# Casting the output-projection and feed-forward weights to bf16 scratch in DRAM during the attention phase

## The chip, the cores and the metric

The kernel runs on the eight cores of one Trainium2 chip. Each core takes one of the eight batch entries and runs the same program on it; the cores do not talk to each other. The metric is the device time in microseconds (us) of the slowest core.

## What is computed

Each core has x of 2048 tokens by 2048 features. The reference, cut to what matters:

```python
q1,k1,q2,k2,v = (heads(x @ w.T) for w in (q1_w,k1_w,q2_w,k2_w,v_w))   # 16 heads of 128
a = softmax(q1 @ k1.T / sqrt(128)) - lam * softmax(q2 @ k2.T / sqrt(128))
x = layernorm(x + merge(a @ v) @ o_w.T)
scale = max(absmax(x, row), 1e-7) / 127;  q = int8(clip(round(x / scale), -128, 127))
f = float16((q @ weight.T) * scale * w_scale + bias)          # weight is int8
x = layernorm(x + f)
```

Three weights matter here. `wqkv` is the per-head weight of the projections, float32. `wo` is o_w transposed, 2048 by 2048 in float32 (16 MB). `wffn` is the feed-forward weight transposed, 2048 by 2048 in int8 (4 MB). All matmuls run in bf16.

## The kernel before, in words

The program has three phases, each a block with one instruction list per engine: TensorE, VectorE, ScalarE, GpSimd and SyncE. Engines meet only through semaphores, and each engine carries out its list strictly in order, so an instruction that waits holds up all that stand behind it. At a change of block all engines meet.

**Attention** (the block `blk`). GpSimd loads x transposed into `xTb`, then the weights of head after head into the two halves of `wq` (L158), 2.5 MB in bf16 each; these DMAs cast from float32 on the way. Heads 0 and 1 are loaded as soon as the queue allows, head h from 2 on once the projections of head h-2 are done. For each head TensorE projects v (16 tiles, L194) and q1, k1, q2, k2 (16 tiles, L206) into the two PSUM tiles psA and psB in turn, and VectorE empties each tile by a cast (`vv`, `q`, `k`). TensorE runs at most two tiles ahead of VectorE (semaphore sPD). Then come four groups of 512 query tokens: TensorE forms scores (L224), ScalarE exponentiates them into `pb` (L260), TensorE adds up the values in pO (L238) and the row sums in pS (L242). At a group's end ScalarE copies pO to `oc` (L268) and VectorE copies pS to `sc_`. One group later VectorE divides: `divide(g2)` has two reciprocals, two products and a sum into `oout`, which has two halves used in turn. SyncE writes each group's `oout` to the DRAM scratch `osc` in four DMAs of 32 KB, one after the other (L169). `divide(g2)` begins by waiting, for g2 of 2 and more, until the four writes of group g2-2 have landed, since it overwrites that half:

```python
ve.wait_ge(sOC2, g2 + 1)
if g2 >= 2:
    ve.wait_ge(sODMA, 64 * (g2 - 1))
ve.reciprocal(r1_sb[:], sc_sb[:, b2:b2 + 512])
```

VectorE's list in the last group of a head reads: `divide` of the group before, wait for TensorE's row sums, copy to `sc_`; and then the first casts of the next head's projections. `divide(2)` therefore stands at the end of head 0, ahead of every cast of head 1.

**Output projection and first layer norm** (`blk2`). GpSimd loads `wo` into `woS` in 16 chunks of 128 rows, cast to bf16 on the way, up to four in flight (L394). SyncE reads `osc` back into `ocol`, four DMAs of 128 KB for each of 16 token tiles, one after the other (L373), then x into `xin` (L380). TensorE multiplies (L428) into pattnL and pattnH; the first token tile waits chunk by chunk for both `woS` and `ocol`. VectorE adds x (`zz`), does the layer norm and the quantization; ScalarE sums, TensorE transposes the quantized rows and ScalarE copies them into `qT`.

**Feed-forward and second layer norm** (`blk3`). SyncE loads `wffn` in 16 int8 chunks of 256 KB into the two halves of `wf8` (L560), one after the other; ScalarE casts each into the bf16 tile `wf_sb` (called wfb in the trace, L588); TensorE starts the first token tile chunk by chunk (L617). The loads wait until the first layer norm is through. SyncE then loads the layer-norm result into `yin` (L576) and writes the output (L568).

Of the kernel before, what the change touches and what calls it, by code (L numbers as in the profile page):

```python
# [9 lines left out]
BF16 = mybir.dt.bfloat16  # L10
F16 = mybir.dt.float16
I8 = mybir.dt.int8
# [4 lines left out]
D = 2048  # L17
S = 2048
H = 16
NC_ = 16  # L20
NT = 16
# [50 lines left out]
def build_program():  # L72
    nc = bass.Bass("TRN2", target_bir_lowering=False)
# [8 lines left out]
    lam_d = nc.dram_tensor("lam", [128, H], F32, kind="ExternalInput").ap()  # L82
    out_d = nc.dram_tensor("out", [S, D], F32, kind="ExternalOutput").ap()
    osc_d = nc.dram_tensor("osc", [NT, H, 128, 128], BF16).ap()
    ysc_d = nc.dram_tensor("ysc", [NT, 128, D], F16).ap()

    with ExitStack() as top:
# [6 lines left out]
        (sWQ, sXT, sPM, sPD, sS, sEXP, sPVD, sCB, sODMA, sAUX,  # L94
         sOI, sXI, sWO, sAR, sZD, sQ, sTR, sTRE, sYD, sYDMA,
         sVST, sSQT, sWF, sWC, sYI, sZ2, sPF, sOUTV, sOUT, sVS2, sSQ2, sID, sVC, sOC,
         sST, sYR, sAFF, sS2T, sAF2, sWO2, sWO3, sWO4, sTQ2, sTQ3, sOC2) = [
            E(nc.semaphore(n)) for n in (
                "sWQ", "sXT", "sPM", "sPD", "sS", "sEXP", "sPVD", "sCB",
                "sODMA", "sAUX", "sOI", "sXI", "sWO", "sAR", "sZD", "sQ",  # L100
                "sTR", "sTRE", "sYD", "sYDMA", "sVST", "sSQT", "sWF", "sWC",
                "sYI", "sZ2", "sPF", "sOUTV", "sOUT", "sVS2", "sSQ2", "sID", "sVC", "sOC",
                "sST", "sYR", "sAFF", "sS2T", "sAF2", "sWO2", "sWO3", "sWO4", "sTQ2", "sTQ3", "sOC2")]
        with nc.Block() as blk0:
            @blk0.gpsimd
            def _(g):
# [9 lines left out]
        with ExitStack() as phb:  # L116
# [14 lines left out]
            t1_sb = Eb(nc.sbuf_tensor("t1", [128, 512], F32))  # L131
            t2_sb = Eb(nc.sbuf_tensor("t2", [128, 512], F32))
            oout_sb = Eb(nc.sbuf_tensor("oout", [128, 1024], BF16))
            psA = Eb(nc.psum_tensor("psA", [128, 1024], F32))
            psB = Eb(nc.psum_tensor("psB", [128, 1024], F32))
            pO = Eb(nc.psum_tensor("pO", [128, 1024], F32))
# [12 lines left out]
            @blk.gpsimd  # L149
            def _(g):  # L150
                g.dma_start(
                    out=xT_sb[:].rearrange("p (c t) -> p c t", c=NC_), in_=xT_d.rearrange("(c p) t -> p c t", p=128)
                ).then_inc(sXT, 16)
                for h in range(H):
                    if h >= 2:
                        g.wait_ge(sPM, (h - 1) * 32)
                    g.wait_ge(sWQ, 16 * h)
                    g.dma_start(out=wq_sb[:, (h % 2) * 10240:(h % 2) * 10240 + 10240],  # L158
                                in_=wqkv_d[h]).then_inc(sWQ, 16)

            @blk.sync
            def _(sy):
                sy.dma_start(out=lam_sb[:], in_=lam_d).then_inc(sAUX, 16)
                for grp in range(H * QT):
                    sy.wait_ge(sCB, grp + 1)
                    h, qt = grp // QT, grp % QT
                    for j in range(4):
                        sy.wait_ge(sODMA, 64 * grp + 16 * j)
                        sy.dma_start(  # L169
                            out=osc_d[qt * 4 + j, h],  # L170
                            in_=oout_sb[:, (grp % 2) * 512 + j * 128:(grp % 2) * 512 + (j + 1) * 128],
                        ).then_inc(sODMA, 16)
# [155 lines left out]
        with nc.sbuf_tensor("qT", [128, NC_ * S], BF16) as qT_sb:  # L328
            with ExitStack() as phc:
# [25 lines left out]

                @blk2.sync
                def _(sy):
                    sy.wait_ge(sODMA, 64 * H * QT)
                    sy.wait_ge(sPVD, 16 * H * QT)
                    sy.wait_ge(sEXP, 16 * H * QT)  # L360
                    sy.wait_ge(sCB, H * QT)

                    def ywrite(tt):
                        sy.wait_ge(sYD, tt + 1)
                        sy.wait_ge(sYDMA, 16 * tt)
                        sy.dma_start(out=ysc_d[tt], in_=yf16_sb[:, (tt % 2) * D:(tt % 2) * D + D]).then_inc(sYDMA, 16)

                    for tt in range(NT):
                        if tt >= 2:
                            sy.wait_ge(sAR, 2 * (tt - 1))  # L370
                        for hq in range(4):
                            sy.wait_ge(sOI, 64 * tt + 16 * hq)
                            sy.dma_start(  # L373
                                out=ocol_sb[:, (tt % 2) * 2048 + hq * 512:(tt % 2) * 2048 + (hq + 1) * 512].rearrange("p (h t) -> p h t", h=4),
                                in_=osc_d[tt, hq * 4:(hq + 1) * 4].rearrange("h p t -> p h t"),
                            ).then_inc(sOI, 16)
                        if tt >= 2:
                            sy.wait_ge(sZD, 2 * (tt - 1))
                        sy.wait_ge(sXI, 16 * tt)
                        sy.dma_start(  # L380
                            out=xin_sb[:, (tt % 2) * D:(tt % 2) * D + D], in_=x_d[tt * 128:(tt + 1) * 128, :]
                        ).then_inc(sXI, 16)
                        if tt >= 2:
                            ywrite(tt - 2)
                    ywrite(NT - 2)
                    ywrite(NT - 1)

                @blk2.gpsimd
                def _(g):
                    g.wait_ge(sPM, 32 * H)  # L390
                    for c in range(NC_):
                        sem = wosem[c % 4]
                        g.wait_ge(sem, 16 * (c // 4))
                        g.dma_start(  # L394
                            out=wo_sb[:, c * D:(c + 1) * D],
                            in_=wo_d[c * 128:(c + 1) * 128, :],
                        ).then_inc(sem, 16)

                @blk2.tensor
                def _(te):  # L400
                    te.wait_ge(sEXP, 16 * H * QT)
                    te.wait_ge(sCB, H * QT)
                    te.wait_ge(sOC, H * QT)
# [35 lines left out]

                @blk2.scalar  # L440
                def _(sc):
                    def evacs(tt):
                        for j in range(NC_):
                            gj = tt * NC_ + j
                            sc.wait_ge(sTR, gj + 1)
                            sc.copy(  # L446
                                qT_sb[:, j * S + tt * 128: j * S + tt * 128 + 128],
                                trb[gj % 2][:, 0:128],
                            ).then_inc(sTRE, 1)
# [23 lines left out]
                def _(ve):  # L473
                    ve = ChainedEng(ve, sVC, vchain[0])
                    ve._n = vchain[1]

                    def post(k):
                        ve.wait_ge(sST, 2 * (k + 1))
# [45 lines left out]

            with ExitStack() as phd:
                Ed = phd.enter_context
                wf8_sb = Ed(nc.sbuf_tensor("wf8", [128, 2 * D], I8))
                wsb_sb = Ed(nc.sbuf_tensor("wsb_sb", [128, D], F32))
                bb_sb = Ed(nc.sbuf_tensor("bb_sb", [128, D], F32))
                wf_sb = Ed(nc.sbuf_tensor("wfb", [128, NC_ * D], BF16))  # L530
                yin_sb = Ed(nc.sbuf_tensor("yin", [128, 2 * D], F16))
                f_sb = Ed(nc.sbuf_tensor("ff", [128, D], F32))
                f16_sb = Ed(nc.sbuf_tensor("f16", [128, D], F16))
# [14 lines left out]
                def _(sy):  # L548
# [4 lines left out]
                    sy.dma_start(out=wsb_sb[:], in_=wsb_d).then_inc(sAUX, 16)  # L553
                    sy.wait_ge(sAUX, 32)
                    sy.dma_start(out=bb_sb[:], in_=bb_d).then_inc(sAUX, 16)  # L555
                    for c in range(NC_):
                        if c >= 2:
                            sy.wait_ge(sWC, c - 1)
                        sy.wait_ge(sWF, 16 * c)
                        sy.dma_start(  # L560
                            out=wf8_sb[:, (c % 2) * D:(c % 2) * D + D], in_=wffn_d[c * 128:(c + 1) * 128, :]
                        ).then_inc(sWF, 16)
                    sy.wait_ge(sYDMA, 16 * NT)

# [17 lines left out]

                @blk3.scalar
                def _(sc):
                    sc.wait_ge(sTRE, NT * NC_)
                    for c in range(NC_):
                        sc.wait_ge(sWF, 16 * (c + 1))
                        sc.copy(wf_sb[:, c * D:(c + 1) * D], wf8_sb[:, (c % 2) * D:(c % 2) * D + D]).then_inc(sWC, 1)  # L588
                    for tt in range(NT):
                        if tt >= 1:  # L590
                            sc.wait_ge(sVS2, tt)
# [14 lines left out]
                @blk3.tensor  # L606
                def _(te):
                    te.wait_ge(sTRE, NT * NC_)
                    te.wait_ge(sZD, 2 * NT)
                    for tt in range(NT):  # L610
                        if tt >= 2:
                            te.wait_ge(sPF, tt - 1)
                        for c in range(NC_):
                            if tt == 0:
                                te.wait_ge(sWC, c + 1)
                            for nt in range(4):
                                mm = te.matmul(  # L617
                                    pffn[tt % 2][:, nt * 512:(nt + 1) * 512],
                                    qT_sb[:, c * S + tt * 128: c * S + tt * 128 + 128],
                                    wf_sb[:, c * D + nt * 512: c * D + nt * 512 + 512],  # L620
                                    start=(c == 0), stop=(c == NC_ - 1),
                                )
                        mm.then_inc(sAR, 1)
# [92 lines left out]
```

## Time and profile before

| | |
|---|---|
| median of 3 runs | 3581.98 us |
| lowest of them | 3581.8 us |
| the profiled execution's own time | 3582.12 us |
| its span, slowest core (core 6) | 3580.6 us |
| spans of the eight cores | 3573.0 to 3580.6 us |
| mean granted TensorE clock of the cores | 0.949 to 0.951 |

All rows below are of core 6 in the profiled execution. The span runs from its first to its last instruction, and 1.5 us of the time lie around it. In rows, L numbers are lines of the kernel before; VectorE's instructions all carry L43, the line of a helper, and are told apart by their tiles. "POOL" is GpSimd, "DVE" VectorE, "ACT" ScalarE, "PE" TensorE, and "SPq" is SyncE's instruction queue.

### The profile page before, as it was taken

How to read it: one execution, taken by the hardware profiler on the slowest of the kernel's cores; microseconds unless marked ns; L12 is line 12 of the kernel's file. 1: busy time of each engine (PE TensorE's matmuls, PEld its weight loads, DVE VectorE, ACT ScalarE, POOL GpSimd, SP SyncE). 2: the span in 40 equal slices, each digit the busy share in tenths (PEclk: the TensorE clock that was granted, in tenths of full speed). 3: DMA queues.
4: the chain of work that ended last, by engine and by line, in shares of the span. 5: the costliest groups of instructions: out<-in, count | busy, mean ns of one | idle time of the engine just before them, and what ended most of it. 6: DMA issues, size and time to landing. Idle time of an engine off the chain costs nothing. (4 is left out here: it accounts for less than half of the span.)

```text
span 3580.6 us, 45658 instructions; the slowest of 8 cores (3573.0 to 3580.6 us)
## 1 busy us (share of the span) xinstructions
PE 3092.2 (86%) x16640; PEld 1401.2 (39%) x16640; DVE 1279.6 (36%) x1521; ACT 1325.7 (37%) x1523; POOL 19.1 (1%) x40
## 2 busy tenths in 40 slices
PE   1999999999999999999999999999999266664897
PEld 1444434343535353444434343535353132221343
DVE  0143333323242423243333323232423154444376
ACT  0152434435261616152534435251617022223432
POOL 0000000000000000000000000000000000000000
PEclk9999999999999999999999999999999587776798
DMA  9101010101010110101010101010000722221233
GB/s 151 32 6 31 5 33 4 33 4 34 2 34 3 36 19 18 32 5 32 5 33 4 33 4 35 3 34 2 6 2 7 132 87 71 76 75 68 89 117 113
DMA packets 89494, 135.07 MB, mean 38 GB/s; under 512 B 72640, under 2 KB 72640, under 8 KB 82880
## 3 DMA queue, kind: packets, MB, share of 16 engines
q0 software_dynamic: 6672, 58.72, 9.6%
q1 hardware_dynamic: 82608, 73.43, 6.7%
q8 instruction: 142, 2.33, 0.3%
q14 instruction: 72, 0.59, 0.1%
HBM read 157.29 MB, written 33.55 MB: 53 GB/s over the span
## 5 line engine op out<-in xcount | busy, mean ns | idle before, releaser
L260 ACT ACTIVATE pb<-psA 128x1024 bf16<-128x1024 f32 x512 | 524.5, 1025 | 1301.1 <-PE psA L224 1301.1
L242 PE MATMUL pS<-pb,ones 128*128 128x512 bf16 x2048 | 610.2, 379 | 0.0
L260 ACT ACTIVATE pb<-psB 128x1024 bf16<-128x1024 f32 x512 | 524.5, 1024 | 132.9 <-PE psB L224 132.9
L238 PE MATMUL pO<-pb,vv 128*128 128x512 bf16 x1024 | 386.8, 378 | 127.6 <-ACT pb L260 116.0
L206 PE MATMUL psB<-xTb,wq 128*128 128x512 bf16 x2048 | 462.9, 379 | 0.0
L206 PE MATMUL psA<-xTb,wq 128*128 128x512 bf16 x2048 | 462.9, 379 | 0.0
L43 DVE RECIPROCAL r<-sc_ 128x512 f32<-128x512 f32 x128 | 429.2, 3353 | 14.1 <-DVE sc_ L43 1.3
L43 DVE COPY sc_<-pS 128x1024 f32<-128x1024 f32 x64 | 78.4, 1225 | 914.9 <-PE pS L242 914.9
L238 PE MATMUL pO<-pb,v 128*128 128x512 bf16 x1024 | 387.6, 379 | 0.0
L224 PE MATMUL psA<-q,k 128*128 128x512 bf16 x1024 | 306.0, 381 | 17.9 <-DVE k L43 17.9
L224 PE MATMUL psB<-q,k 128*128 128x512 bf16 x1024 | 305.1, 380 | 0.0
L238 PEld LDWEIGHTS pO<-pb,vv 128*128 128x128 bf16 x1024 | 98.2, 96 | 516.7 <-issue 508.2
L206 PEld LDWEIGHTS psB<-xTb,wq 128*128 128x128 bf16 x2048 | 200.4, 98 | 241.6
L242 PEld LDWEIGHTS pS<-pb,ones 128*128 128x128 bf16 x2048 | 197.3, 96 | 245.9 <-issue 3.2
L206 PEld LDWEIGHTS psA<-xTb,wq 128*128 128x128 bf16 x2048 | 199.7, 98 | 237.9
L194 PE MATMUL psA<-wq,xTb 128*128 128x128 bf16 x2048 | 137.5, 221 | 76.7 <-DMA wq<-wqkv 73.9
L428 PE MATMUL pattnL<-woS,ocol 128*128 128x512 bf16 x512 | 144.2, 450 | 65.0 <-DMA ocol<-osc 65.0
L412 PE MATMUL ptrA<-ident,qbf 128*128 128x128 bf16 x128 | 33.2, 259 | 144.1 <-ACT qT L446 137.0
L224 PEld LDWEIGHTS psA<-q,k 128*128 128x128 bf16 x1024 | 99.0, 98 | 143.7 <-issue 27.0
L194 PEld LDWEIGHTS psA<-wq,xTb 128*128 128x128 bf16 x2048 | 122.1, 99 | 82.7 <-issue 79.1
L617 PE MATMUL pffnA<-wfb,qT 128*128 128x512 bf16 x512 | 127.6, 409 | 28.0 <-ACT wfb L588 28.0
L224 PEld LDWEIGHTS psB<-q,k 128*128 128x128 bf16 x1024 | 100.1, 98 | 122.2 <-issue 1.8
(72 smaller groups left out, 1949.8 us busy)
## 6 DMA issues: line engine op xcount, KB each, us to landing
wq<-wqkv POOLq DMA_DIRECT2D x16, 2560.0 KB, 18.7
xin<-x SPq DMA_DIRECT2D x16, 1024.0 KB, 5.9
out<-oo SPq DMA_DIRECT2D x16, 1024.0 KB, 4.8
xTb<-xT POOLq DMA_DIRECT2D x1, 8192.0 KB, 56.4
osc<-oout SPq DMA_DIRECT2D x256, 32.0 KB, 1.4
woS<-wo POOLq DMA_DIRECT2D x16, 512.0 KB, 12.7
ocol<-osc SPq DMA_DIRECT2D x64, 128.0 KB, 2.9
ysc<-yf SPq DMA_DIRECT2D x16, 512.0 KB, 3.0
```

What stands on the lines that cost most here:

```text
L43: inst = f(*a, **k)
L194: mm = te.matmul(projb[g % 2][:, 0:128], xT_sb[:, c * S + tt * 128: c * S + tt * 128 + 128], wslice(4, c), start=(c == 0), stop=(c == NC_ ...
L206: mm = te.matmul(projb[g % 2][:, 0:512], wslice(m, c), xT_sb[:, c * S + qt * 512: c * S + qt * 512 + 512], start=(c == 0), stop=(c == NC_ ...
L224: te.matmul(sbank[c % 2][:, j * 512:(j + 1) * 512], kk[:, c * 128:(c + 1) * 128], qq[:, qt_ * 512:(qt_ + 1) * 512], start=True, stop=True, ...
L238: te.matmul(pO[:, j * 512:(j + 1) * 512], vv[:, cc * 128:(cc + 1) * 128], pslc, start=(cc == 0), stop=(cc == NC_ - 1))
L242: mm = te.matmul(pS[:, j * 512:(j + 1) * 512], ones_sb[:], pslc, start=(cc == 0), stop=(cc == NC_ - 1))
L260: sc.activation(pb_sb[:, (c % 2) * 1024:(c % 2) * 1024 + 1024], sbank[c % 2][:], AF.Exp, scale=INV_SQRT_HD,).then_inc(sEXP, 1)
L412: te.transpose(trb[gj % 2][:, 0:128], qb_sb[:, j * 128:(j + 1) * 128], id_sb[:],).then_inc(sTR, 1)
L428: mm = te.matmul(path[half][:, (nt - half * 2) * 512:(nt - half * 2) * 512 + 512], ocol_sb[:, (tt % 2) * 2048 + c * 128:(tt % 2) * 2048 + ...
L617: mm = te.matmul(pffn[tt % 2][:, nt * 512:(nt + 1) * 512], qT_sb[:, c * S + tt * 128: c * S + tt * 128 + 128], wf_sb[:, c * D + nt * 512: ...
```

## The change

Two DRAM scratch tensors are added, `wob` and `wfb`, 8 MB in bf16 each, and an SBUF staging tile `stg` of two halves of 512 KB. During the attention phase, right behind its issue of head 1's weights, GpSimd issues 32 casting loads into the halves of `stg` in turn: 16 chunks of `wo`, then 16 chunks of `wffn`. Each waits until the load before it has landed (sCV) and until the write two before it has landed (sCS). SyncE writes each staged chunk to `wob` or `wfb`; its 32 writes stand ahead of the loop that writes `osc`, and each waits for its load and for the write before. In the second phase `woS` is loaded from `wob`, without a cast. In the third, SyncE loads `wfb` straight into the bf16 tile, 16 chunks of 512 KB one after the other; `wf8` and ScalarE's 16 casts are gone. The blocks behind also wait for sCS at their start; in `blk2` that holds for SyncE, TensorE, ScalarE and VectorE.

```diff
@@ -82,6 +82,8 @@
     osc_d = nc.dram_tensor("osc", [NT, H, 128, 128], BF16).ap()
+    wob_d = nc.dram_tensor("wob", [NC_, 128, D], BF16).ap()
+    wfb_d = nc.dram_tensor("wfb", [NC_, 128, D], BF16).ap()
...
@@ -131,6 +133,7 @@
             oout_sb = Eb(nc.sbuf_tensor("oout", [128, 1024], BF16))
+            stg_sb = Eb(nc.sbuf_tensor("stg", [128, 2 * D], BF16))
...
@@ -157,10 +160,26 @@
                     g.wait_ge(sWQ, 16 * h)
                     g.dma_start(out=wq_sb[:, (h % 2) * 10240:(h % 2) * 10240 + 10240],
                                 in_=wqkv_d[h]).then_inc(sWQ, 16)
+                    if h == 1:
+                        for i in range(2 * NC_):
+                            src_ap = (wo_d[(i % NC_) * 128:(i % NC_) * 128 + 128, :]
+                                      if i < NC_ else
+                                      wffn_d[(i % NC_) * 128:(i % NC_) * 128 + 128, :])
+                            g.wait_ge(sCV, 16 * i)
+                            if i >= 2:
+                                g.wait_ge(sCS, 16 * (i - 1))
+                            g.dma_start(
+                                out=stg_sb[:, (i % 2) * D:(i % 2) * D + D], in_=src_ap
+                            ).then_inc(sCV, 16)
 
             @blk.sync
             def _(sy):
                 sy.dma_start(out=lam_sb[:], in_=lam_d).then_inc(sAUX, 16)
+                for i in range(2 * NC_):
+                    dst = wob_d[i % NC_] if i < NC_ else wfb_d[i % NC_]
+                    sy.wait_ge(sCV, 16 * (i + 1))
+                    sy.wait_ge(sCS, 16 * i)
+                    sy.dma_start(out=dst, in_=stg_sb[:, (i % 2) * D:(i % 2) * D + D]).then_inc(sCS, 16)
                 for grp in range(H * QT):
                     sy.wait_ge(sCB, grp + 1)
...
@@ -388,16 +408,18 @@
                     g.wait_ge(sPM, 32 * H)
+                    g.wait_ge(sCS, 16 * NC_)
                     for c in range(NC_):
                         sem = wosem[c % 4]
                         g.wait_ge(sem, 16 * (c // 4))
                         g.dma_start(
                             out=wo_sb[:, c * D:(c + 1) * D],
-                            in_=wo_d[c * 128:(c + 1) * 128, :],
+                            in_=wob_d[c],
                         ).then_inc(sem, 16)
...
@@ -553,12 +577,11 @@
                     sy.dma_start(out=bb_sb[:], in_=bb_d).then_inc(sAUX, 16)
+                    sy.wait_ge(sCS, 32 * NC_)
                     for c in range(NC_):
-                        if c >= 2:
-                            sy.wait_ge(sWC, c - 1)
                         sy.wait_ge(sWF, 16 * c)
                         sy.dma_start(
-                            out=wf8_sb[:, (c % 2) * D:(c % 2) * D + D], in_=wffn_d[c * 128:(c + 1) * 128, :]
+                            out=wf_sb[:, c * D:(c + 1) * D], in_=wfb_d[c]
                         ).then_inc(sWF, 16)
...
@@ -582,10 +605,6 @@
                 @blk3.scalar
                 def _(sc):
-                    sc.wait_ge(sTRE, NT * NC_)
-                    for c in range(NC_):
-                        sc.wait_ge(sWF, 16 * (c + 1))
-                        sc.copy(wf_sb[:, c * D:(c + 1) * D], wf8_sb[:, (c % 2) * D:(c % 2) * D + D]).then_inc(sWC, 1)
                     for tt in range(NT):
...
@@ -612,7 +631,7 @@
                             if tt == 0:
-                                te.wait_ge(sWC, c + 1)
+                                te.wait_ge(sWF, 16 * (c + 1))
```

SyncE at the start of the attention phase (`lam_sb` is a small constant, `osc` the attention scratch). Before:

```order
L163 DMA lam_sb<-lam 128x16
L169 DMA osc<-oout 128x128 [waits sCB,sODMA]
L169 DMA osc<-oout 128x128 [waits sODMA] x3
L169 DMA osc<-oout 128x128 [waits sCB,sODMA]
L169 DMA osc<-oout 128x128 [waits sODMA] x3
```

And now:

```order
L177 DMA lam_sb<-lam 128x16
L182 DMA wob<-stg 128x2048 [waits sCV,sCS] x16
L182 DMA wfb<-stg 128x2048 [waits sCV,sCS] x16
L188 DMA osc<-oout 128x128 [waits sCB,sODMA]
L188 DMA osc<-oout 128x128 [waits sODMA] x3
L188 DMA osc<-oout 128x128 [waits sCB,sODMA]
L188 DMA osc<-oout 128x128 [waits sODMA] x3
```

The 32 new writes stand between `lam_sb` and the first write of `osc`, whose row is one of 64 such pairs.

GpSimd from its first load on. Before:

```order
L151 DMA xTb<-xT 128x16x2048
L158 DMA wq<-wqkv 128x10240 [waits sWQ] x2
L158 DMA wq<-wqkv 128x10240 [waits sPM,sWQ] x14
L116 UNCONDITIONAL_BRANCH
L388 UNCONDITIONAL_BRANCH [waits barrier_Pool_Activation_PE_DVE_SP_gather]
```

And now:

```order
L154 DMA xTb<-xT 128x16x2048
L161 DMA wq<-wqkv 128x10240 [waits sWQ] x2
L171 DMA stg<-wo 128x2048 [waits sCV] x2
L171 DMA stg<-wo 128x2048 [waits sCV,sCS] x14
L171 DMA stg<-wffn 128x2048 [waits sCV,sCS] x16
L161 DMA wq<-wqkv 128x10240 [waits sPM,sWQ] x14
```

The 32 staging loads stand behind the weights of heads 0 and 1 and ahead of those of heads 2 to 15.

SyncE at the start of the feed-forward phase (`wsb_sb` and `bb_sb` are scale and bias, `wf` the int8 tile, `wfsb` the bf16 tile). Before:

```order
L553 DMA wsb_sb<-wsb 128x2048 [waits sAR,sZD,sTRE,sAUX]
L555 DMA bb_sb<-bb 128x2048 [waits sAUX]
L560 DMA wf<-wffn 128x2048 [waits sWF] x2
L560 DMA wf<-wffn 128x2048 [waits sWC,sWF] x14
L576 DMA yin<-ysc 128x2048 [waits sYDMA,sYI]
```

And now:

```order
L577 DMA wsb_sb<-wsb 128x2048 [waits sAR,sZD,sTRE,sAUX]
L579 DMA bb_sb<-bb 128x2048 [waits sAUX]
L583 DMA wfsb<-wfb 128x2048 [waits sCS,sWF]
L583 DMA wfsb<-wfb 128x2048 [waits sWF] x15
L599 DMA yin<-ysc 128x2048 [waits sYDMA,sYI]
```

The wait for ScalarE (sWC) is gone from 14 loads, and the loads write the bf16 tile.

## Rows read from the trace of the kernel before

**Rows 1.** The page: its head and its first part (busy us, share, instructions)

```profile
span 3580.6 us, 45658 instructions; the slowest of 8 cores (3573.0 to 3580.6 us)
...
PE 3092.2 (86%) x16640; PEld 1401.2 (39%) x16640; DVE 1279.6 (36%) x1521; ACT 1325.7 (37%) x1523; POOL 19.1 (1%) x40
```

**Rows 2.** By window: busy us of PE, PEld, DVE, ACT, POOL; clock; DMA share; GB/s

```profile
2788.00:2852.00 64.00, 13.61 (x32) 4.18 (x33) 0.00 (x0) 0.00 (x0) 8.46 (x16) 0.53 0.89 159
...
3292.00:3348.00 56.00, 28.36 (x62) 6.71 (x63) 0.00 (x0) 31.54 (x17) 0.00 (x0) 0.50 0.38 122
```

**Rows 3.** The chain that ended last, feed-forward phase (start us, us, what)

```profile
3297.75 4.98 DMA wf<-wffn
...
3342.43 3.00 DMA wf<-wffn
3345.51 1.91 ACT wfb L588
...
3347.55 1.86 PE pffnA L617 x4
```

**Rows 4.** GpSimd's timeline at the kernel's start (start us, us, what [idle before <-releaser])

```profile
3.98 0.55 POOL L158 DMA_DIRECT2D wq<-wqkv  x1
74.27 0.53 POOL L158 DMA_DIRECT2D wq<-wqkv  x1 [69.74 <-DMA wq<-wqkv]
```

**Rows 5.** DMA issues (times issued, KB each, median us from issue to landing)

```profile
wq<-wqkv POOLq DMA_DIRECT2D x16, 2560.0 KB, 18.7
...
osc<-oout SPq DMA_DIRECT2D x256, 32.0 KB, 1.4
...
ocol<-osc SPq DMA_DIRECT2D x64, 128.0 KB, 2.9
ysc<-yf SPq DMA_DIRECT2D x16, 512.0 KB, 3.0
...
wsb_sb<-wsb SPq DMA_DIRECT2D x1, 1024.0 KB, 4.8
```

**Rows 6.** Landing times from the answers for two tiles, woS and then yin

```profile
DMA to landing us min/median/max: 7.1/12.7/18.8
...
DMA to landing us min/median/max: 3.1/5.6/5.6
```

**Rows 7.** VectorE's timeline at the end of head 0

```profile
228.97 6.81 DVE L43 RECIPROCAL r<-sc_ 128x512 f32<-128x512 f32 x2
...
237.47 0.69 DVE L43 TENSOR_TENSOR oout<-t 128x512 bf16<-128x512 f32 x1
252.12 1.23 DVE L43 COPY sc_<-pS 128x1024 f32<-128x1024 f32 x1 [13.95 <-PE pS L242]
253.44 0.29 DVE L43 CAST vv<-psA 128x128 bf16<-128x128 f32 x1
```

**Rows 8.** SyncE's DMA issues for the last attention group (start us, us, what)

```profile
2784.21 4.83 SPq L169 DMA_DIRECT2D osc<-oout  x4
```

**Rows 9.** TensorE's timeline as the first matmuls start, slow and then fast

```profile
73.88 1.86 PE L194 MATMUL psA<-wq,xTb 128*128 128x128 bf16 x16 [73.88 <-DMA wq<-wqkv]
...
78.81 1.06 PE L194 MATMUL psB<-wq,xTb 128*128 128x128 bf16 x16
```

**Rows 10.** All engines' timeline at the start of the output projection

```profile
2790.01 2.12 POOL L394 DMA_DIRECT2D woS<-wo  x4 [450.91 <-POOLq L116]
2790.46 52.24 SPq L373 DMA_DIRECT2D ocol<-osc  x4
2797.64 0.53 POOL L394 DMA_DIRECT2D woS<-wo  x1 [5.52 <-DMA woS<-wo]
...
2842.52 3.57 PE L428 MATMUL pattnL<-woS,ocol 128*128 128x512 bf16 x8 [12.33 <-DMA ocol<-osc]
...
2848.84 3.57 PE L428 MATMUL pattnL<-woS,ocol 128*128 128x512 bf16 x8 [2.74 <-DMA ocol<-osc]
...
2852.58 1.23 DVE L43 TENSOR_TENSOR zz<-pattnL,xin 128x1024 f32<-128x1024 f32 x1 [68.51 <-PE pattnL L428]
```

More of the change, by code:

```diff
@@ L96, in build_program @@
          sVST, sSQT, sWF, sWC, sYI, sZ2, sPF, sOUTV, sOUT, sVS2, sSQ2, sID, sVC, sOC,
-         sST, sYR, sAFF, sS2T, sAF2, sWO2, sWO3, sWO4, sTQ2, sTQ3, sOC2) = [
+         sST, sYR, sAFF, sS2T, sAF2, sWO2, sWO3, sWO4, sTQ2, sTQ3, sOC2, sCV, sCS) = [
             E(nc.semaphore(n)) for n in (
@@ L102, in build_program @@
                 "sYI", "sZ2", "sPF", "sOUTV", "sOUT", "sVS2", "sSQ2", "sID", "sVC", "sOC",
-                "sST", "sYR", "sAFF", "sS2T", "sAF2", "sWO2", "sWO3", "sWO4", "sTQ2", "sTQ3", "sOC2")]
+                "sST", "sYR", "sAFF", "sS2T", "sAF2", "sWO2", "sWO3", "sWO4", "sTQ2", "sTQ3", "sOC2", "sCV", "sCS")]
         with nc.Block() as blk0:
@@ L400, in _ @@
                 def _(te):
+                    te.wait_ge(sCS, 32 * NC_)
                     te.wait_ge(sEXP, 16 * H * QT)
@@ L441, in _ @@
                 def _(sc):
+                    sc.wait_ge(sCS, 32 * NC_)
                     def evacs(tt):
@@ L475, in _ @@
                     ve._n = vchain[1]
+                    ve.wait_ge(sCS, 32 * NC_)
                     def post(k):
@@ L526, in build_program @@
                 Ed = phd.enter_context
-                wf8_sb = Ed(nc.sbuf_tensor("wf8", [128, 2 * D], I8))
                 wsb_sb = Ed(nc.sbuf_tensor("wsb_sb", [128, D], F32))
                 bb_sb = Ed(nc.sbuf_tensor("bb_sb", [128, D], F32))
-                wf_sb = Ed(nc.sbuf_tensor("wfb", [128, NC_ * D], BF16))
+                wf_sb = Ed(nc.sbuf_tensor("wfsb", [128, NC_ * D], BF16))
                 yin_sb = Ed(nc.sbuf_tensor("yin", [128, 2 * D], F16))
@@ L555, in _ @@
                     sy.dma_start(out=bb_sb[:], in_=bb_d).then_inc(sAUX, 16)
+                    sy.wait_ge(sCS, 32 * NC_)
                     for c in range(NC_):
-                        if c >= 2:
-                            sy.wait_ge(sWC, c - 1)
                         sy.wait_ge(sWF, 16 * c)
                         sy.dma_start(
-                            out=wf8_sb[:, (c % 2) * D:(c % 2) * D + D], in_=wffn_d[c * 128:(c + 1) * 128, :]
+                            out=wf_sb[:, c * D:(c + 1) * D], in_=wfb_d[c]
                         ).then_inc(sWF, 16)
```

## The prediction

> **What bounds the kernel now.** I began with the page's first part. TensorE is busy for 3092.2 of 3580.6 us, 86% of the span; beside its own weight loads no other engine passes 37% [rows 1]. So TensorE sets the time wherever it runs without gaps, and a weight load matters only where TensorE has nothing to do meanwhile. The question is therefore where TensorE stands still, and for what.
>
> The windows show two such places. From 2788 to 2852 us TensorE is busy for 13.61 of 64 us while the DMA engines are at 0.89 of their time; from 3292 to 3348 us it is busy for 28.36 of 56 us, at a granted clock of 0.50 [rows 2]. The first is the start of the output projection, the second the start of the feed-forward phase. Together the engine idles some 78 us there, and this is all that cheaper weight loads could win.
>
> The timeline says what the first place waits for [rows 10]. Four loads of `woS` are issued at 2790.01, and SyncE's four `ocol` loads from 2790.46 on. The third quarter of matmuls starts at 2842.52, on the landing of the third `ocol` load: three small DMAs took 52.0 us, 17.3 us each, where the median for their kind is 2.9 us [rows 5]. They share the DMA engines with the 16 float32 loads. The last quarter starts 6.3 us later, at 2848.84, and VectorE has its first tile at 2852.58. From there on the phase runs at its own pace, so whatever is won before 2852 should reach the end.
>
> The chain of waits tells of the second place [rows 3]: SyncE's int8 loads follow one another from 3297.75 on, the last is issued at 3342.43 and takes 3.00 us, ScalarE's cast takes 1.91 us, and TensorE has the last chunk at 3347.55. That is 44.7 us for 15 steps, the first of them 4.98 us long and the other 14 at 2.84 us.
>
> **The change, part by part.**
>
> *Staging on GpSimd, f32 half.* I need the time of one casting load of 512 KB that nothing else follows in the queue. The shortest `woS` load, with others issued behind it, took 7.1 us [rows 6], and the next issue followed at 2797.64, that is 0.5 us after the landing [rows 10]. A load therefore costs 7.6 us where each waits for the one before. The 2560 KB load of head weights takes 18.7 us [rows 5], so 2048 KB more cost 11.6 us, or 2.9 us per 512 KB; the fixed part is 4.2 us. The chain starts behind head 1's weights, issued at 74.27 [rows 4] and landing at 93.0. Load 0 is queued right behind them and lands 2.9 us later, at 95.9. Fifteen more at 7.6 us end at 209.9.
>
> *Staging, int8 half.* The trace has no int8 load with a cast. From below it is bounded by an uncast load of the same 512 KB written, 3.1 us at least [rows 6], plus 0.5, so 3.6 us. From above by the cast load of as many elements, 7.6 us. If the fixed part of 4.2 us is the casting queue's and the written bytes set the rest, it is 4.2 + 1.7 + 0.5 = 6.4 us, where 1.7 is the 1024 KB load's 4.8 less 3.1 [rows 5, 6]. I take 6.5: the queue's fixed part is shown, and only the rate is open. Sixteen give 104, and the last load lands at 313.9.
>
> The Trainium skill speaks against both prices. Its page "DMA: Bandwidth & Descriptors", section "Anatomy of one DMA — SWDGE (gpsimd) path", fits such a DMA as 2.0 us plus the bytes over 436 GB/s. By that an f32 load of 1 MB read would take 4.4 us and an int8 one 3.2 us, as an estimate, and with 0.5 us each the chain would end near 229. The trace disagrees: head weights (5.2 MB read) would take 14.0 us by the rule, and took 18.7 [rows 5].
>
> *SyncE's writes.* Each of the 32 writes is 512 KB from SBUF to DRAM, 3.0 us by the row of `ysc` [rows 5]. It runs beside the next load and is shorter, so only the last counts: 316.9. The writes of `osc` stand behind it on SyncE. Group 0's result has long been ready by then, two groups before `divide(2)`. Its four writes take up to 6.2 us (4.83 for four issues with their waits [rows 8], plus the last landing of 1.4 [rows 5]), so they are done at 323.1.
>
> *Who waits for that.* `divide(2)` starts at 228.97 in the kernel before [rows 7] and now cannot start until 323.1. Behind it on VectorE stand the copy of group 3's sums and every cast of head 1's projections; TensorE gets two tiles ahead and stops. The division takes 238.16 - 228.97 = 9.2 us, and VectorE was idle 13.95 us behind it, before the copy at 252.12. So `divide(2)` may start as late as 242.9 for nothing; every microsecond after that is lost. The stall is 323.1 - 242.9 = 80.2 us. TensorE then comes back slow: after its first idle stretch the three tiles from 73.88 to 78.81 took 4.9 us, where a tile at speed takes 1.06 [rows 9], so 1.8 us more. Sum: **+82 us**. Group 1's writes need 6.2 us right after, far ahead of `divide(3)`, and the two engines have no other debt, so the stall happens once. It is not won back, since TensorE is the bound of the phase.
>
> Head 2's weights are issued after the staging, near 314 instead of at the end of head 0's projections. A head takes about 170 us (2790.01 less 73.88, over 16), so they are needed near 414, and later still with the stall. This is free, and would cost only if staging passed 395.
>
> *Output projection.* `woS` now comes without a cast and reads half the bytes. At 1.7 us per 512 KB the 16 loads need 27 us and 4.2 fixed, until about 2821 on the old time axis. A small `ocol` DMA that shared with a load twice as long took 17.3 us; I let the sharing halve with the load, so three take 26 us, until 2816.5, and the last quarter of matmuls starts 6.3 us later at 2822.8 instead of 2848.84, 26 us sooner. For the nearness of the load's end at 2821 I give back 2: **-24 us**. Bounds: nothing, if the bytes written set the time of a load; and -29 us, if the `ocol` loads ran at 2.9 us each and only the `woS` loads' 31 us were left, with TensorE at their heels.
>
> *Feed-forward.* The loads become 512 KB in one queue, 3.1 us at least against 2.84 for a step before. With 0.15 us between them: first step 5.4 us beside the load of `bb_sb`, 14 at 3.25 make 45.5, the last lands 3.1 later, at 3351.7 counted from 3297.75. TensorE takes it at once; the cast's 1.91 us is gone, which this count already holds. Against 3347.55 that is **+4 us**. Bounds: +1 at 3.1 a step, +11 at 3.7. ScalarE's casts cost nothing beside this today, being hidden in the next load, so removing them wins nothing but the last.
>
> Sum against the profiled execution's own 3582.1 us, which is level with the median of 3582.0: +82 - 24 + 4 = +62, **3644 us**, 1.7% slower. Measurement of this kernel tells about 2%, or 71.6 us, from no change, so the forecast is "within 2%", on its slow side.
>
> **Rivals.**
>
> 1. *The element count sets a casting load.* Then int8 loads cost 7.6 us like the f32 ones: 95.9 + 31 x 7.6 = 331.5, `osc` done at 340.7, stall 97.8 + 1.8, sum +80, **3662 us**, slower by 2.2%. For it speaks that nothing in the rows tells read bytes from elements; against it, that the int8 chunk reads a quarter of the bytes. It decides from an int8 step of 7.1 us on.
>
> 2. *No stall.* If serial loads run as quickly as uncast ones, the steps are 5.3 us (4.8 + 0.5) and 3.6 us: 95.9 + 79.5 + 57.6 = 233.0, `osc` done at 242.2, just inside the free 242.9. Only -24 + 4 is left: **3562 us**, 0.6% faster. Against it stands the 7.1 us of the shortest `woS` load. By the rule of the Trainium skill quoted above it would come out the same way.
>
> 3. *The projection wins nothing.* If `woS` loads are bound by what they write or by GpSimd's part, `ocol` still takes 17 us each. Then +82 + 4 = **3668 us**, slower by 2.4%. Against it: the uncast 1024 KB load takes 4.8 us [rows 5], half of what two more casting chunks and their fixed part cost (10.0).
>
> **How the numbers follow.** The forecast gets 0.50, rival 1 gets 0.28, rival 2 gets 0.12 and rival 3 gets 0.10. Slower by over 2% is most of rival 1, rival 3 and the upper edge of the forecast: 0.38. Faster by over 2% needs 3510 us, which not even the absent stall gives: 0.02. The rest, 0.60, is within 2%. The range runs from 3572, leaving out most of rival 2, to 3680, with rivals 1 and 3 inside it and room for writes that slow the loads.
>
> **What would show it.** In the timeline of the changed kernel GpSimd's 32 staging issues should be 7.6 us apart and then 6.5; SyncE's first `osc` write should be near 317, some 90 us late; VectorE should have one idle stretch of some 94 us before `divide(2)`, ended by the `osc` DMA; and TensorE one gap of about 80 us between head 0 and head 1. The first `zz` should come about 38 us after `woS` begins where it took 62.6 before, give or take 10, and the last feed-forward chunk 54 us after the first issue. The forecast is wrong if VectorE's gap is absent or over 115 us, or if the int8 steps pass 7.1 us.

## The result and the profile after

The changed kernel takes 3641.33 us, the median of 8 runs, against 3581.98 of before; the ratio is 1.0162, with a 95% interval of 1.0151 to 1.0174. That is slower by 1.6%, and inside the 2% that was named as the bound of "no change". The forecast was 3644 us. Medians of some kernels below stand far above their lowest run because the cores of one die were disturbed in some executions; for these the ratio, which leaves such runs out, and single runs are given.

The page of the changed kernel. The profiled execution took 3638.64 us; its slowest core is core 1, where it was core 6 before [rows 1], and the rows from here on are of core 1 unless another is named.

```profile
span 3637.1 us, 45807 instructions; the slowest of 8 cores (3616.3 to 3637.1 us)
...
PE 3093.3 (85%) x16640; PEld 1399.4 (38%) x16640; DVE 1279.3 (35%) x1521; ACT 1295.1 (36%) x1507; POOL 36.0 (1%) x72
```

TensorE's busy time is the same within 1.1 us, so all of the difference is idle time. GpSimd's timeline shows the staging (start us, us, what [idle before <-releaser]).

```profile
75.39 0.53 POOL L161 DMA_DIRECT2D wq<-wqkv  x1 [70.83 <-DMA wq<-wqkv]
75.91 0.55 POOL L171 DMA_DIRECT2D stg<-wo  x1
99.54 0.53 POOL L171 DMA_DIRECT2D stg<-wo  x1 [23.08 <-DMA stg<-wo]
...
207.89 0.53 POOL L171 DMA_DIRECT2D stg<-wffn  x1 [6.21 <-DMA stg<-wo]
...
289.14 0.53 POOL L171 DMA_DIRECT2D stg<-wffn  x1 [5.54 <-DMA stg<-wffn]
289.69 0.53 POOL L161 DMA_DIRECT2D wq<-wqkv  x1
```

Load 1 is issued at 99.54, half a microsecond after load 0 has landed behind head 1's weights. The f32 steps average (207.89 - 99.54) / 15 = 7.2 us, the int8 steps (289.14 - 207.89) / 15 = 5.4 us. Head 2's weights follow at 289.69. SyncE's timeline shows the writes, merged (start us, us from the first to the last, what).

```profile
99.15 108.59 SPq L182 DMA_DIRECT2D wob<-stg  x16
213.26 81.69 SPq L182 DMA_DIRECT2D wfb<-stg  x16
295.10 122.68 SPq L188 DMA_DIRECT2D osc<-oout  x16
```

The first `osc` write is issued at 295.10. VectorE's timeline, to be compared with [rows 7]:

```profile
224.07 1.23 DVE L43 COPY sc_<-pS 128x1024 f32<-128x1024 f32 x1 [13.60 <-PE pS L261]
315.39 6.81 DVE L43 RECIPROCAL r<-sc_ 128x512 f32<-128x512 f32 x2 [90.09 <-DMA osc<-oout]
...
326.02 0.29 DVE L43 CAST vv<-psA 128x128 bf16<-128x128 f32 x1
```

`divide(2)` starts at 315.39, after 90.09 us without work, ended by the `osc` DMA. Over the eight cores this wait was 73.6 to 90.1 us, and the cores' spans, 3616.3 to 3637.1 us, follow it. TensorE's timeline shows the other end of the same wait, to be compared with [rows 9]:

```profile
249.09 1.06 PE L213 MATMUL psB<-wq,xTb 128*128 128x128 bf16 x16
326.45 1.86 PE L213 MATMUL psA<-wq,xTb 128*128 128x128 bf16 x16 [76.30 <-DVE vv L43]
328.11 1.73 PE L213 MATMUL psB<-wq,xTb 128*128 128x128 bf16 x16
329.68 1.06 PE L213 MATMUL psA<-wq,xTb 128*128 128x128 bf16 x16
```

Its first row is the last tile before the gap: TensorE stood still for 76.30 us and came back with two slow tiles of 1.86 and 1.73 us before the usual 1.06. The granted clock was 0.53 of full speed from 326.4 to 329.7 us and 1.00 from there to 338.

Start of the output projection, all engines, to be compared with [rows 10]:

```profile
2863.93 2.09 POOL L415 DMA_DIRECT2D woS<-wob  x4 [449.32 <-POOLq L118]
2864.33 21.71 SPq L393 DMA_DIRECT2D ocol<-osc  x4
...
2885.86 1.01 PE L450 MATMUL pattnL<-woS,ocol 128*128 128x512 bf16 x2 [0.86 <-DMA ocol<-osc]
...
2894.51 1.01 PE L450 MATMUL pattnL<-woS,ocol 128*128 128x512 bf16 x2 [1.99 <-DMA ocol<-osc]
...
2901.09 1.01 PE L450 MATMUL pattnL<-woS,ocol 128*128 128x512 bf16 x2 [0.38 <-DMA woS<-wob]
2902.28 1.22 DVE L43 TENSOR_TENSOR zz<-pattnL,xin 128x1024 f32<-128x1024 f32 x1 [44.40 <-PE pattnL L450]
```

From the first `woS` load to VectorE's first tile it is 38.4 us, 62.6 before on core 6. The four `ocol` loads take 21.71 us to the last issue where they took 52.24. The last chunks now wait for `woS` and no longer for `ocol`.

The chain of waits at the feed-forward start (start us, us, what), to be compared with [rows 3]:

```profile
3347.33 5.83 DMA wfsb<-wfb
3353.22 3.56 DMA wfsb<-wfb
...
3404.36 1.86 PE pffnA L636 x4
3406.22 14.92 PE pffnB L636 x64
```

From the second on, the loads land in 3.1 to 3.8 us, one step taking 3.4 us on average instead of 2.8, and the last chunk is used at 3404.36, 57.0 us behind the first issue; before it was 49.8 on core 6.

Since the slowest cores differ, the account is made on core 1 in both traces. Rows for core 1 of the kernel before, from GpSimd's timeline, from VectorE's twice, and from the chain of waits.

```profile
2787.24 2.12 POOL L394 DMA_DIRECT2D woS<-wo  x4 [450.73 <-POOLq L116]
```

```profile
226.57 6.81 DVE L43 RECIPROCAL r<-sc_ 128x512 f32<-128x512 f32 x2
...
249.72 1.23 DVE L43 COPY sc_<-pS 128x1024 f32<-128x1024 f32 x1 [13.95 <-PE pS L242]
```

```profile
2848.38 1.23 DVE L43 TENSOR_TENSOR zz<-pattnL,xin 128x1024 f32<-128x1024 f32 x1 [67.12 <-PE pattnL L428]
```

```profile
3292.01 5.04 DMA wf<-wffn
...
3342.68 15.67 PE pffnB L617 x64
```

| stretch, core 1 | before, us | after, us | difference | forecast |
|---|---|---|---|---|
| start to the first `woS` load | 2787.24 | 2863.93 | +76.7 | +82 |
| to VectorE's first `zz` | 61.1 | 38.4 | -22.8 | -24 |
| to the first feed-forward load | 443.6 | 445.0 | +1.4 | 0 |
| to the second feed-forward tile | 50.7 | 58.9 | +8.2 | +4 |
| to the end of the span | 231.6 | 230.9 | -0.7 | 0 |
| span | 3574.3 | 3637.1 | +62.8 | +62 |

Core 1 is an extreme. Over the eight cores the first stretch grew by 59.1 (core 6) to 76.7 us (core 1), and the second shrank by 22.8 (core 1) to 29.8 us (core 6). The metric goes by the slowest core, and it is there that the forecast fits.

### The profile page after: what moved, and what is told of

Its sections match the earlier page's. It is cut to its first block and busy times, and to the rows that moved or that the text cites. A ratio compares the mean times of both kernels' runs of the same rounds, so it can differ in the third digit from the quotient of the medians.

```text
span 3637.1 us, 45807 instructions; the slowest of 8 cores (3616.3 to 3637.1 us)
## 1 busy us (share of the span) xinstructions
PE 3093.3 (85%) x16640; PEld 1399.4 (38%) x16640; DVE 1279.3 (35%) x1521; ACT 1295.1 (36%) x1507; POOL 36.0 (1%) x72
## 5 line engine op out<-in xcount | busy, mean ns | idle before, releaser
L43 DVE RECIPROCAL r<-sc_ 128x512 f32<-128x512 f32 x128 | 429.2, 3353 | 104.1 <-DMA osc<-oout 90.1
L636 PE MATMUL pffnA<-wfsb,qT 128*128 128x512 bf16 x512 | 127.7, 409 | 36.4 <-DMA wfsb<-wfb 36.4
```

Source lines behind the costliest of these rows:

```text
L43: inst = f(*a, **k)
L636: mm = te.matmul(pffn[tt % 2][:, nt * 512:(nt + 1) * 512], qT_sb[:, c * S + tt * 128: c * S + tt * 128 + 128], wf_sb[:, c * D + nt * 512: ...
```

## Experiments

Each was timed beside the kernel before on the same chip, which took 3582.5 us beside the first four experiments and 3582.2 beside the last three.

### Stage wo alone

```diff
-                        for i in range(2 * NC_):
+                        for i in range(NC_):
```

The same in SyncE's loop, the waits for sCS behind it lowered to 16 writes, and the feed-forward phase as in the kernel before.

> Only wo is staged (16 loads and 16 writes, in the same place in the lists); the feed-forward weight is loaded and cast as in the kernel before. Theory (the time is lost because the osc writes stand behind the staging on SyncE): the staging ends near 208 us, group 0's osc writes land by about 228, before the 240 up to which divide(2) is free, so VectorE has no wait on osc there and only the output projection's gain is left: 23 us under before, 3559 us. Rival (the staging traffic itself slows the attention phase, whatever the order): 16 of 24 MB written and read stay, so about two thirds of the stall of 77 us stay, near 3610 us.

Measured: 3555.34 us, ratio to before 0.9926 (0.9903 to 0.9949). SyncE's and VectorE's timelines on core 1:

```profile
206.01 36.62 SPq L188 DMA_DIRECT2D osc<-oout  x12
```

```profile
228.06 6.81 DVE L43 RECIPROCAL r<-sc_ 128x512 f32<-128x512 f32 x2 [0.41 <-DMA osc<-oout]
```

The staging is done at 206, `osc` of group 0 has landed by 228.06, and `divide(2)` is held up for 0.41 us, which it can afford. The stall is gone with half the loads, as the theory has it; two thirds of it did not stay (that share is 24 of 36 MB read and written, and not 16 of 24 as I had counted). 206 to 228 is tight: 22 us for four writes that took 6 in the kernel before [rows 8], here too beside head 2's weights, which were issued at 197.62. Some 12 us more would have begun to cost.

### Hold back head 2's weights

```diff
+                    if h == 2:
+                        g.wait_ge(sODMA, 64)
                     g.wait_ge(sWQ, 16 * h)
```

The result had shown something that I had not forecast: between the first `osc` issue at 295.10 and `divide(2)` at 315.39 lie 20.3 us, for four DMAs that I had put at 6.2. The DMAs of the changed kernel that were issued from 289 to 316 us (times, KB, median us to landing):

```profile
wq<-wqkv POOLq DMA_DIRECT2D x1, 2560.0 KB, 20.5
...
wfb<-stg SPq DMA_DIRECT2D x1, 512.0 KB, 15.8
```

The last staging write took 15.8 us where the median of its kind is 2.9, beside the 2.5 MB of head 2 that take 20.5. The four `osc` writes were issued beside both.

> The changed kernel, with head 2's weight load held back until group 0's four osc writes have landed. Theory (those writes took 20 us instead of 6 because they share the DMA engines with that 2.5 MB load, and divide(2) waits for them): the four writes take 6 to 7 us, divide(2) starts about 14 us sooner, 3627 us. Rival (they are late because of the last staging write, or of the staging as a whole): no change, 3641 us. If the held-back load came late for head 2, the time would rise; it should not, with over 100 us to spare.

Measured: 3624.44 us, ratio 1.0118 (1.0095 to 1.0141), 17 us under the changed kernel by the medians and 16 by the ratios. SyncE's and VectorE's timelines on core 1:

```profile
292.77 26.19 SPq L190 DMA_DIRECT2D osc<-oout  x7
```

```profile
300.01 6.81 DVE L43 RECIPROCAL r<-sc_ 128x512 f32<-128x512 f32 x2 [71.72 <-DMA osc<-oout]
```

From the first `osc` issue to `divide(2)` it is 7.2 us instead of 20.3. The last staging write stands where it stood, so the rival falls: a bulk load in another queue, which nobody waited for, cost 13 of the stall's 76 us. Head 2 did not miss its weights.

### Spread the staging

```diff
-                    if h == 1:
-                        for i in range(2 * NC_):
+                    if 1 <= h <= 8:
+                        for i in range(4 * (h - 1), 4 * h):
...
-                for i in range(2 * NC_):
-                    dst = wob_d[i % NC_] if i < NC_ else wfb_d[i % NC_]
...
+                    i = grp
+                    if i < 32:
+                        dst = wob_d[i % NC_] if i < NC_ else wfb_d[i % NC_]
```

The `+` lines of SyncE stand at the end of the loop over the groups, behind the four `osc` writes.

> The same 32 staging loads and writes, spread: GpSimd issues four loads behind each of the weight loads of heads 1 to 8, and SyncE issues one staging write behind the osc writes of each of the groups 0 to 31. Theory (order on SyncE): no stall at divide(2), the gain of the output projection (23) and the loss of the feed-forward phase (8) stay: 3567 us. Rival (traffic): the same bytes move in the attention phase, so the time stays near 3641 us.

Measured: 3563.8 us in two runs, ratio 0.995 (0.9926 to 0.9974). VectorE's timeline, core 6:

```profile
228.32 6.81 DVE L43 RECIPROCAL r<-sc_ 128x512 f32<-128x512 f32 x2
```

There is no wait in front of `divide(2)`. All the staging's bytes, 20 MB read from the weights and 16 MB written to the scratch, still move in the attention phase, and on core 1 it ends only 0.7 us later than in the kernel before (first `woS` load at 2787.89 against 2787.24). Spread like this the traffic costs next to nothing; the order on SyncE did. The kernel is 18.7 us under before; the -22.8 and +8.2 of the table make 14.6 of that. On core 1 the span is 15.3 us shorter.

The same kernel corrects a price of mine. Its staging issues on core 6 (times, KB, median us to landing), then those of the changed kernel on core 1:

```profile
stg<-wo POOLq DMA_DIRECT2D x16, 512.0 KB, 5.7
...
wob<-stg SPq DMA_DIRECT2D x16, 512.0 KB, 2.6
stg<-wffn POOLq DMA_DIRECT2D x16, 512.0 KB, 3.5
wfb<-stg SPq DMA_DIRECT2D x16, 512.0 KB, 2.6
```

```profile
stg<-wo POOLq DMA_DIRECT2D x16, 512.0 KB, 6.4
wob<-stg SPq DMA_DIRECT2D x16, 512.0 KB, 2.7
stg<-wffn POOLq DMA_DIRECT2D x16, 512.0 KB, 4.8
wfb<-stg SPq DMA_DIRECT2D x16, 512.0 KB, 2.9
```

In the spread kernel, where most of these loads have neither head weights nor a staging write beside them, the medians of the eight cores are 5.1 to 6.1 us and 3.4 to 3.5 us. In the changed kernel, where the write of the chunk before runs beside each load, they are 6.2 to 6.6 us and 4.2 to 4.8 us. That it is this write which makes the difference, and not the other cores' loads at the same time, is likely but not shown.

### Stage, but don't use it

```diff
-                            in_=wob_d[c],
+                            in_=wo_d[c * 128:(c + 1) * 128, :],
```

Together with the feed-forward phase of the kernel before; the scratch is written and not read.

> The staging stays as in the changed kernel, but both weights are loaded in the later phases as in the kernel before, so the scratch is written and never read. Theory (three separate terms: stall +77, projection -23, feed-forward +8 by the profiles): only the stall is left, 3659 us. Rival (the later phases gain or lose because the whole schedule has moved): 3641 us plus or minus nothing that the terms explain, that is under 3650 or over 3670 us.

Measured: 3652.85 us, ratio 1.0194 (1.0171 to 1.0218), so +70 by the medians where +77 was expected; 11.5 us over the changed kernel, where the projection and the feed-forward terms together make 14.6. VectorE's timeline on core 1:

```profile
305.68 6.81 DVE L43 RECIPROCAL r<-sc_ 128x512 f32<-128x512 f32 x2 [80.06 <-DMA osc<-oout]
```

`divide(2)` starts at 305.68 here, 10 us before the changed kernel's 315.39 on the same core, with the same instructions up to there. The stall thus varies by some 10 us between executions and cores, and the 7 us missing from the sum lie within that. By stretches the core's first `woS` load is 67.1 us late, the projection's start takes 58.0 us (61.1 before) and the feed-forward's 2.1 us more than before, so with the two weights loaded as before both gain and loss are nearly gone. The three terms are separate as far as this can tell.

### Two staging loads in flight

```diff
-                            g.wait_ge(sCV, 16 * i)
+                            cvs = (sCV, sCV2)[i % 2]
+                            g.wait_ge(cvs, 16 * (i // 2))
```

SyncE's wait for a load goes by the same two semaphores.

> The changed kernel with two staging loads in flight: each half of stg has its own semaphore, and a load waits only until its half has been written out, no longer for the load before. Theory (a staging step is mostly fixed latency of one DMA, 7.2 us with a cast from float32 and 5.4 from int8, and the stall follows the end of the staging): a half is busy for a load and a write, 6.4 + 2.8 + 1 us and 4.8 + 2.9 + 1 us, so the steps are 5.1 and 4.4 us, the staging ends some 50 us sooner, and the time is near 3591 us. Rival (the steps are the DMA engines' rate, set by bytes or elements): the steps stay, 3641 us.

Measured: 3607.18 to 3612.67 us, ratio 1.0082 (1.0053 to 1.0111). GpSimd's timeline on core 0: the 4th and the 16th load, then the second and the last int8 load.

```profile
106.52 0.53 POOL L172 DMA_DIRECT2D stg<-wo  x1 [2.37 <-DMA wob<-stg]
...
182.80 0.53 POOL L172 DMA_DIRECT2D stg<-wo  x1 [2.37 <-DMA wob<-stg]
...
195.35 0.53 POOL L172 DMA_DIRECT2D stg<-wffn  x1 [2.21 <-DMA wob<-stg]
...
256.21 0.53 POOL L172 DMA_DIRECT2D stg<-wffn  x1 [2.30 <-DMA wfb<-stg]
```

That is (182.80 - 106.52) / 12 = 6.4 us for an f32 step, expected 5.1, and (256.21 - 195.35) / 14 = 4.3 us for an int8 step, expected 4.4. On the same core the steps of the changed kernel are 7.1 and 5.2 us. The f32 half was a miss: with two in flight a load's median landing rose from 6.4 to 8.0 us on this core. What slows the pair is not shown; the DMA engines were busy for 0.75 of their time there, against 0.66 in the changed kernel. The int8 half behaved as serial latency. The time fell by 31 us instead of 50, and the theory holds for the stall, which followed the end of the staging: `divide(2)` starts at 284.35 on core 0, where it was 308.31 in the changed kernel. Head 2's weights got in the way here too, of the last but one staging write, which took 18.0 us beside them.

### Four feed-forward loads in flight, over the spread staging

```diff
-                        sy.wait_ge(sWF, 16 * c)
+                        wsem = (sWF, sWF2, sWF3, sWF4)[c % 4]
+                        sy.wait_ge(wsem, 16 * (c // 4))
```

TensorE's wait for a chunk goes by the same four semaphores.

> The spread kernel (e3_spread, 3564 us) with up to four of the 16 feed-forward weight loads in flight, each with a semaphore of its own, where the changed kernel has one. Theory (the feed-forward start is a chain of serial DMA latencies, 3.3 us each, of which 1.7 us is data): the 16 loads take about 33 us instead of 57, and the time is near 3540 us. Rival (the loads are at the DMA engines' rate already): 3564 us.

Measured: 3538.97 and 3539.18 us, ratio 0.9883 (0.9854 to 0.9911). The chain of waits on core 1:

```profile
3266.05 8.18 DMA wfsb<-wfb
...
3286.57 6.01 DMA wfsb<-wfb
...
3292.71 1.02 PE pffnA L638 x4
```

From the first load at 3264.4 to the last chunk's matmuls at 3292.71 it is 28 us, where one load at a time took 57. This version beats both kernels, by 1.2% and 2.8%.

### Four int8 loads in flight, wo staged alone

The same edit to the first experiment's kernel, with four buffers of 256 KB in `wf8` and ScalarE's casts kept.

> The wo-only kernel (e1_wo_only, 3555 us) with four int8 buffers and up to four int8 loads in flight; ScalarE still casts them. Theory (serial latency is what the feed-forward start waits for, and the loads, not the cast, set it): the loads run ahead and ScalarE's 16 casts of 1.9 us take over, 31 us plus about 7 before the first, 38 us instead of 50, so 3543 us. Rival (the cast was the limit all along, which the move to bf16 scratch would have cured): no change, 3555 us.

Measured: 3542.11 us in the one run that can be compared, so there is no interval; in the profiled execution cores 0 to 3 took 3534.8 to 3539.3 us. ScalarE's timeline on core 1:

```profile
3273.69 1.28 ACT L615 ACT_TABLE_LOAD   x1 [12.70 <-DMA wf<-wffn]
3274.98 28.89 ACT L615 CAST wfsb<-wf 128x2048 bf16<-128x2048 int8 x16
```

The 16 casts run back to back in 28.89 us, 1.8 each: now the cast is the limit, and a low one, and the rival, that it had been the limit all along, falls. Having one int8 load in flight and not four had cost 13 us; staging the feed-forward weight in bf16 as well buys some 3 us more than that, by the one run that there is.

## Why the prediction was right

**The stall, +82 forecast, +76.7 measured.** The mechanism was right in each link: GpSimd's chain of loads, SyncE's list, the four `osc` writes, `divide(2)`, the casts of head 1, TensorE. Stage wo alone and the spread kernel show it by removing it. Its size was right by errors that cancel, on core 1 as follows. Load 0 landed 3.1 us later than forecast. The f32 steps were 7.2 us and not 7.6, 5.7 us less over 15. The int8 steps were 5.4 and not 6.5; with the other two terms the last load landed near 294.5, 19.4 us ahead of the forecast 313.9. That much was too dear. Too cheap was the step "its four writes take up to 6.2 us": from the landing of the last load to `divide(2)` I had 9.2 us and it took 20.9, nearly 12 more. `divide(2)` came 7.7 us early in all.

That shortened the stall by only 5.3 us because the time up to which `divide(2)` is free was core 6's, 242.9. On core 1 it was 226.57 + 13.95 = 240.5 before, and the changed kernel ran 1.2 us ahead of that (its copy of group 2's sums is at 224.07, that of the kernel before at 225.24), so about 239.3. The two slow tiles cost 1.5 us, forecast 1.8. The forecast was worked out from core 6's rows, and knows no spread between the cores: core 6 lost 59.1 us in this stretch and the eight cores 69.8 on average. It comes near the measured time because the metric takes the core that lost most, which is luck.

The step whose mechanism was missed is in the paragraph on SyncE's writes. I had noted that head 2's weights are issued right behind the staging, and asked only whether they would be in time for head 2. I did not ask what they do to the DMAs beside them, though [rows 10] showed 128 KB loads at 17.3 us beside bulk loads, and I had used that row for the projection.

**The price of a casting load.** The split into 4.2 us fixed and 2.9 us per 512 KB came from two rows of which one, the 7.1 us of `woS`, was taken beside `ocol` traffic. With little beside it the load lands in 5.1 to 6.1 us by the spread kernel. In the staging chain, with a write beside it, it takes 6.4. So the row's neighbour was replaced by another of nearly the same weight, and 7.6 stood near 7.2 by that luck. For the int8 load I had said that the queue's fixed part and the written bytes set the step, 6.4 us. With little beside it the whole load lands in 3.5 us, less than the 4.2 us that I had put down as the queue's fixed part and called shown. That split was wrong.

That is where the rule of the Trainium skill stands ("DMA: Bandwidth & Descriptors", section "Anatomy of one DMA — SWDGE (gpsimd) path"): 4.4 us by the bytes read and 3.2 by the bytes written, as estimates, against medians of 5.1 to 6.1 and 3.4 to 3.5 in the spread kernel. It was nearer for the int8 load than my price, and too low for both once a write ran beside them, 6.4 and 4.8.

**Rival 1**, an int8 step of 7.6 us like the f32 one, fell with 5.4: the two loads have as many elements, and land in 6.4 and 4.8 us. **Rival 2**, no stall, fell with VectorE's wait of 90.09 us. **Rival 3**, no gain in the projection, fell with -22.8.

**The projection, -24 forecast, -22.8 measured.** The small `ocol` loads shrank with the weight load beside them, and by more than I had assumed: three took 21.5 us (2864.33 to 2885.86) and not 26. The `woS` loads were the slower part: I had them end 31 us after the first issue, and TensorE waited for the last of them until 2901.09, 37.2 us after it. So the uncast load is cheaper, as assumed (7.6 us to landing in the median, 13.0 before, both on core 1), but the wait that ends last is another than in my sum, and -24 is near by two errors that cancel.

**The feed-forward, +4 forecast, +8.2 measured.** The direction was right, and the terms were too small. "14 at 3.25" was the least landing time of a row plus 0.15 us, with nothing for the spread from load to load; the 14 steps took 47.2 us and not 45.5, the first 5.9 and not 5.4, and the last load landed in 3.8 us and not 3.1. With the hand-over to TensorE that makes 3.1 of the 4.2 us. The rest is that the old chain was 1 us shorter on core 1 than on core 6. The lower bound that I gave for this term is also wrong: at 3.1 us a step the sum comes to +2, not +1. Another 1.4 us lie ahead of the first load, where the scale load took 5.99 us instead of 4.83.

What stays open is why the staging ran 10 to 13 us faster on some cores and executions than on others with the same instructions. All cores read and write at once; no run here takes the others away.

## What to carry to other kernels

Background work that is put ahead of a loop in an engine's list is not in the background: count when it ends, and compare with the first time that anything behind it is waited for. The same instructions between the loop's turns cost next to nothing here. And where a phase starts with a chain of loads, look first at how many are in flight: going from one to four was worth 25 us with bf16 loads and 13 us with int8 ones, and the int8 loads need no staging of that weight for it.

## What was unexpected of the hardware

A 512 KB write to DRAM took 15.8 us instead of 2.9, and four 32 KB writes 20 us instead of 6, beside one 2.5 MB casting load that GpSimd had issued; with that load held back the four took 7.2 us, and the kernel was 17 us faster. DMAs of two queues that share no data and no semaphore are still neighbours.

A chain of casting loads did not get quicker in proportion when a second was put in flight: on core 0 the f32 steps went from 7.1 to 6.4 us, the int8 steps from 5.2 to 4.3.
